# Layer-0 mixture of experts: from all tokens through all experts to dispatched 128-row tiles

### What does this kernel compute?

```python
B*S, D, E, TOPK, FFN = 2048, 128, 8, 2, 448
hn = rms(h, g2).reshape(T, D)
probs = softmax(hn @ w_gate.T)
tv, ti = top_k(probs, TOPK)
tv = tv / sum(tv)
rw = zeros((T, E)).at[arange(T)[:, None], ti].set(tv)
moe = zeros((T, D))
for e in range(E):
    up = silu(hn @ qgroup(w1[e]).T) * (hn @ qgroup(w3[e]).T)
    moe = moe + rw[:, e:e + 1] * (up @ qgroup(w2[e]).T)
return h + moe.reshape(B, S, D)
```

### What was edited?

The dense loop goes. After the routing, VectorE counts the chosen pairs (token, expert), rounds each expert's count up to whole tiles of 128 and gives each pair a slot in one of 39 tiles; a series of one-hot matmuls turns slots into lists of row numbers, and a small table tells each tile's expert. Token rows go to DRAM, GpSimd gathers tile after tile by an indirect DMA, six tiles ahead. TensorE reads the tile's expert number into a register, which addresses the weights. A tile is one f32 transpose, one f32 matmul of 448 columns each for up and gate, four transposes of the hidden values and four down matmuls. Results are scattered to DRAM as one row per pair, fetched back in four groups and added with their weights. The gate and up weights are kept in f32 instead of bf16 and carry their scales, multiplied in where the blocks are rounded; two later multiplications by the scales go. Semaphores that layer 1 shares get higher bases.

```diff
+TILES0 = (2 * B * S + E * (P - 1)) // P
...
-        w1T = RA.cut([P, E * F0 // 2]).bitcast(BF16)
-        w3T = RA.cut([P, E * F0 // 2]).bitcast(BF16)
+        w1T = RA.cut([P, E * F0])
         w2T = RA.cut([P, E, CF, D])
...
+        w3T = QALL[:, AT_W1:AT_W3, :].rearrange("p k d -> p (k d)")[:, 0:E * F0]
...
-            v.tensor_scalar(blocks, blocks, MAGIC, None, ALU.subtract).then_inc(own.sem, own.one())
+            v.scalar_tensor_tensor(blocks, blocks, MAGIC, QS[:, bass.ds(QN * i, QN)].unsqueeze(2).to_broadcast([P, QN, P]),
+                                   ALU.subtract, ALU.mult).then_inc(own.sem, own.one())
...
-        scaled_weights(AT_SMALL, 20)
+        m.n_quant = 1
+        prog["dve"].append(lambda v: v.memset(m.mx[:, :], 0.0).then_inc(s_quant, 1))
+        prog["pe"].append(lambda p: p.wait_ge(s_quant, 1))
...
-        scaled_weights(AT_W2, NGR)
...
-        def experts(kf, w_in, w_gate, w_out, gain, norm, gate, residual, scales=None):
...
-            parts = [m.X3[:, k, :] for k in range(3)] if scales else [XGT[:, :]]
...
-        experts(KF, lambda e, c: w1T[:, e * F0 + c * KF:e * F0 + (c + 1) * KF],
-                lambda e, c: w3T[:, e * F0 + c * KF:e * F0 + (c + 1) * KF],
-                lambda e, c: w2T[0:KF, e, c, :], m.gains[:, 4:5],
-                norm_rms, 4, XIN, scales=(QS[:, AT_W1:AT_W3], QS[:, AT_W3:AT_W2]))
...
+        load("layer0_dispatch", [(tb0, t["const_dispatch0"])])
...
         prog["pool"].append(masks_pool)
+        def place_pairs(v):
...
+            v.tensor_tensor(CH0, SEL[:, 0, :], SEL[:, 1, :], ALU.add).then_inc(s_chosen, 1)
...
+            then(v.tensor_scalar(tiles, a[0][:, NT - 1, :], 1.0 / 128.0, 63.5 / 128.0, ALU.mult, ALU.add))
+            then(v.tensor_scalar(tiles, tiles, MAGIC, MAGIC, ALU.add, ALU.subtract))
...
+            then(v.tensor_scalar(tile, slot, 1.0 / 128.0, -63.5 / 128.0, ALU.mult, ALU.add))
+            then(v.tensor_scalar(tile, tile, MAGIC, MAGIC, ALU.add, ALU.subtract))
+            then(v.scalar_tensor_tensor(lane, tile, -128.0, slot, ALU.mult, ALU.add))
+            for q in range(4):
+                js = slice(8 * q, 8 * q + 8)
+                v.tensor_tensor(LO0[:, js, :], lane[:, js].unsqueeze(2).to_broadcast([P, 8, P]),
+                                iota0.unsqueeze(1).to_broadcast([P, 8, P]), ALU.is_equal).then_inc(s_lo, 1)
+                if q == 0:
+                    then(v.tensor_tensor(HI0, tile.unsqueeze(2).to_broadcast([P, 2 * NT, NS0]),
+                                         iota0[:, 0:NS0].unsqueeze(1).to_broadcast([P, 2 * NT, NS0]), ALU.is_equal))
+                    v.tensor_scalar(HV0[:, :, 0, :], HI0, lane_id0, None, ALU.mult).then_inc(s_hi, 1)
+                    v.tensor_tensor(HV0[:, :, 1, :], HI0, pair_id0.unsqueeze(2).to_broadcast([P, 2 * NT, NS0]), ALU.mult)\
+                        .then_inc(s_hi, 1)
+            v.wait_ge(s_hi, 2)
+            then(v.tensor_tensor(CMP0, end.unsqueeze(1).to_broadcast([P, NS0, E]), tile_no0, ALU.is_le))
+            texp = m.R1[:, 512:512 + NS0]
+            then(v.tensor_reduce(texp, CMP0, AX.X, ALU.add))
+            v.tensor_scalar(TEXP, texp, float(E - 1), None, ALU.min).then_inc(s_listed, 1)
...
+            v.tensor_scalar(FROM0, row, 0.0, None, ALU.max).then_inc(s_listed, 1)
+            v.tensor_tensor(TO0, pair, spare0, ALU.add).then_inc(s_listed, 1)
...
+        def store_rows0(q):
+            q.wait_ge(s_r["normed"], n_rows0)
+            q.dma_start(rows1.rearrange("(t p) d -> p t d", p=P), m.ROUTE_XN.rearrange("p (t d) -> p t d", d=D))\
+                .then_inc(s_rows, 16)
+        prog["sp"].append(store_rows0)
+        def move_pairs(g):
+            g.wait_ge(s_rows, 16)
+            g.wait_ge(s_listed, 3)
+            def gather(j):
+                g.indirect_dma_start(XS0[:, j, :], None, rows1[:, :],
+                                     bass.IndirectOffsetOnAxis(ap=FROM0[:, j:j + 1], axis=0)).then_inc(s_moved[j % 8], 16)
+            def scatter(j):
+                g.wait_ge(ev["summed"].sem, f0["summed"] + j + 1)
+                g.indirect_dma_start(back0[:, :], bass.IndirectOffsetOnAxis(ap=TO0[:, j:j + 1], axis=0),
+                                     XS0[:, j, :], None).then_inc(s_scattered, 16)
+            AHEAD0 = 6
+            for j in range(AHEAD0):
+                gather(j)
+            for j in range(NS0):
+                if j + AHEAD0 < NS0:
+                    gather(j + AHEAD0)
+                scatter(j)
+        prog["pool"].append(move_pairs)
+        def pairs_pe(p):
+            expert = {}
+            def turn_rows(j):
+                p.wait_ge(s_moved[j % 8], 16 * (j // 8 + 1))
+                if j >= 1:
+                    p.wait_ge(ev["group_T"].sem, f0["group_T"] + j)
+                p.transpose(m.TPS[:, 0:P], XS0[:, j, :], m.ident[:, :]).then_inc(ev["group_turned"].sem, 1)
+            def up(j):
+                u = j % 2
+                e = expert[j] = p.value_load(TEXP[0:1, j:j + 1], min_val=0, max_val=E - 1)
+                p.wait_ge(ev["group_T"].sem, f0["group_T"] + j + 1)
+                if j >= 2:
+                    p.wait_ge(ev["silued"].sem, f0["silued"] + j - 1)
+                    p.wait_ge(ev["hidden"].sem, f0["hidden"] + j - 1)
+                for bank, w in ((m.RING, w1T), (m.PS, w3T)):
+                    p.matmul(bank[:, 512 * u:512 * u + F0], XE0[:, u, :], w[:, bass.ds(e * F0, F0)], start=True, stop=True)\
+                        .then_inc(ev["up"].sem, 1)
+            def turn_hidden(j):
+                u = j % 2
+                p.wait_ge(ev["hidden"].sem, f0["hidden"] + j + 1)
+                if j >= 2:
+                    p.wait_ge(s_hidden_kept, j - 1)
+                for c in range(CF):
+                    ins = p.transpose(m.PTP[0:KF, 512 * u + c * P:512 * u + (c + 1) * P], HID0[:, u, c * KF:(c + 1) * KF],
+                                      m.ident[:, :])
+                ins.then_inc(s_hidden_turned, 1)
+            def down(j):
+                u = j % 2
+                e = expert[j]
+                p.wait_ge(s_hidden_kept, j + 1)
+                if j >= 1:
+                    p.wait_ge(ev["summed"].sem, f0["summed"] + j)
+                for c in range(CF):
+                    ins = p.matmul(m.OPS[:, 0:P], HT0[0:KF, u, c * P:(c + 1) * P],
+                                   w2T[0:KF, bass.ds(e, 1), c, :].rearrange("p a d -> p (a d)"),
+                                   start=(c == 0), stop=(c == CF - 1))
+                ins.then_inc(ev["down"].sem, 1)
+            p.wait_ge(s_listed, 3)
+            turn_rows(0)
+            turn_rows(1)
+            up(0)
+            for j in range(NS0):
+                if j + 2 < NS0:
+                    turn_rows(j + 2)
+                if j + 1 < NS0:
+                    up(j + 1)
+                turn_hidden(j)
+                if j:
+                    down(j - 1)
+            down(NS0 - 1)
+        def pairs_act(s):
+            def keep_turned(j):
+                s.wait_ge(ev["group_turned"].sem, f0["group_turned"] + j + 1)
+                if j >= 2:
+                    s.wait_ge(ev["up"].sem, f0["up"] + 2 * (j - 1))
+                s.activation(XE0[:, j % 2, :], m.TPS[:, 0:P], ACT.Identity, scale=m.gains[:, 4:5])\
+                    .then_inc(ev["group_T"].sem, 1)
+            def keep_hidden(j):
+                s.wait_ge(s_hidden_turned, j + 1)
+                if j >= 2:
+                    s.wait_ge(ev["down"].sem, f0["down"] + j - 1)
+                s.activation(HT0[0:KF, j % 2, :], m.PTP[0:KF, 512 * (j % 2):512 * (j % 2) + 512], ACT.Copy)\
+                    .then_inc(s_hidden_kept, 1)
+            keep_turned(0)
+            keep_turned(1)
+            for j in range(NS0):
+                u = j % 2
+                s.wait_ge(ev["up"].sem, f0["up"] + 2 * j + 1)
+                if j >= 2:
+                    s.wait_ge(ev["hidden"].sem, f0["hidden"] + j - 1)
+                s.activation(SG0[:, u, 0:F0], m.RING[:, 512 * u:512 * u + F0], ACT.Silu).then_inc(ev["silued"].sem, 1)
+                if j + 2 < NS0:
+                    keep_turned(j + 2)
+                if j:
+                    keep_hidden(j - 1)
+            keep_hidden(NS0 - 1)
+            for g in range(NG):
+                s.wait_ge(s_back[g], 32)
+                for i in range(GROUP):
+                    t_ = GROUP * g + i
+                    ins = s.activation(YB0[:, 1, t_, :], YB0[:, 1, t_, :], ACT.Copy, scale=WK0[:, 1, t_:t_ + 1])
+                ins.then_inc(ev["group_T"].sem, 1)
+        def pairs_dve(v):
+            own = Own(v, m.own_dve)
+            def keep(j):
+                v.wait_ge(ev["down"].sem, f0["down"] + j + 1)
+                v.tensor_copy(XS0[:, j, :], m.OPS[:, 0:P]).then_inc(ev["summed"].sem, 1)
+            v.scalar_tensor_tensor(X[:, :], XIN[:, :], m.tg[:, 4:5], X[:, :], ALU.mult, ALU.add).then_inc(own.sem, own.one())
+            for j in range(NS0):
+                u = j % 2
```

(224 more changed lines are left out.)

22 lines of the change are left out of this document (11 added, 11 removed).

### What does the profiler show before the change?

One profiled execution on the slowest core, in us unless ns is written; L12 is line 12 of the kernel. 1 busy time (PEld: TensorE's weight loads), 2 busy tenths in 40 slices (PEclk: granted clock), 3 DMA queues, 4 the chain that ended last, 5 costly groups with the idle time before them and its releaser, 6 DMA issues.

```text
span 2534.0 us, 41180 instructions
## 1 busy us (share of the span) xinstructions
PE 1909.1 (75%) x15847; PEld 1512.8 (60%) x16010; DVE 1456.3 (57%) x3171; ACT 870.2 (34%) x1651; POOL 400.4 (16%) x291
## 2 busy tenths in 40 slices
PE   3996787767776699997998375849888888848933
PEld 3885665556565466665777363637566666637722
DVE  5885877666666444443566505654445355447765
ACT  2453433411111223322555024624443444414422
POOL 1111111111111100030111162231010111102200
PEclk9998878777878699998999597969898888869966
DMA  9000000200000000001000511000000000000000
GB/s 219 17 0 1 1 0 0 67 1 0 0 0 0 10 1 0 0 1 37 7 6 2 112 40 44 8 1 1 1 0 0 0 0 0 1 5 8 6 1 17
DMA packets 65604, 38.87 MB, mean 15 GB/s; under 512 B 20247, under 2 KB 61031, under 8 KB 65255
## 3 DMA queue, kind: packets, MB, share of 16 engines
q1 hardware_dynamic: 63975, 34.96, 5.8%
q0 software_dynamic: 1536, 2.62, 0.5%
HBM read 34.17 MB, written 5.51 MB: 16 GB/s over the span
## 4 chain that ended last, share of the span: by engine, by line
PE 50%; DVE 28%; ACT 9%; issue 7%; POOL 3%; DVEq 1%; DMA 1%; SPq 1%; ACTq 0%; POOLq 0%
PE PS L2268 5%; PE PTP L1499 5%; PE RING L2268 3%; PE RING L901 3%; PE RING L1483 3%; PE PTP L2268 3%; PE PS L1487 3%; PE TPS L2268 2%; PE PS L191 2%; DVE rs L361 2%; PE OPS L252 2%; PE RING L235 2%; ACT work_arena L322 2%; PE OPS L2268 2%; PE RING L474 1%
## 5 line engine op out<-in xcount | busy, mean ns | idle before, releaser
L391 POOL TENSOR_TENSOR work_arena<-work_arena,rs 128x1024 f32<-128x1024 f32 (+1 forms) x64 | 109.2, 1707 | 741.1 <-DVE rs L368 567.1
L1536 ACT ACTIVATE work_arena<-RING,QS 112x512 f32<-112x512 f32 x128 | 88.0, 687 | 224.3 <-PE PS L1487 224.3
L252 PE MATMUL OPS<-arena_b,work_arena 128*128 128x128 f32 x896 | 136.2, 317 | 22.4 <-ACT work_arena L306 22.4
L1573 DVE SCALAR_TENSOR_TENSOR work_arena<-PS,QS,work_arena 112x512 f32<-112x512 f32 x128 | 95.8, 750 | 98.6 <-ACT work_arena L1536 98.4
L252 PEld LDWEIGHTS OPS<-arena_b,work_arena 128*128 128x128 f32 x896 | 126.2, 226 | 41.3 <-ACT work_arena L306 28.1
L901 PE MATMUL RING<-xT,arena_b 128*128 128x128 f32 x1024 | 138.6, 293 | 4.8 <-ACT xT L283 3.6
L901 PEld LDWEIGHTS RING<-xT,arena_b 128*128 128x128 f32 x1024 | 131.3, 208 | 8.7 <-ACT xT L283 5.4
L1483 PE MATMUL RING<-work_arena,arena_a 128*112 128x512 bf16 x384 | 108.7, 393 | 29.5 <-DVE work_arena L1573 18.4
L2599 POOL TENSOR_TENSOR arena_b<-work_arena,arena_b 128x256 f32<-128x256 f32 x64 | 54.6, 879 | 479.5 <-ACT work_arena L2410 479.5
L1499 PEld LDWEIGHTS PTP<-arena_a,work_arena 112*128 112x128 f32 x1024 | 118.5, 192 | 2.8
L1499 PE MATMUL PTP<-arena_a,work_arena 112*128 112x128 f32 x1024 | 118.9, 275 | 0.0
(11 more groups left out here) (484 smaller groups left out, 4562.8 us busy)
## 6 DMA issues: line engine op xcount, KB each, us to landing
arena_a<-in_L_ffn_w SPq DMA_DIRECT2D x2, 1792.0 KB, 20.7
cx<-in_ctx SPq DMA_DIRECT2D x48, 64.0 KB, 1.8
expert_rows<-in_const_zeros SPq DMA_DIRECT2D x1, 2048.0 KB, 18.5
arena_b<-in_L_ffn_experts_inter SPq DMA_DIRECT2D x1, 2048.0 KB, 10.9
arena_a<-in_L_ffn_experts_out SPq DMA_DIRECT2D x8, 256.0 KB, 4.9
work_arena<-expert_rows SPq DMA_DIRECT2D x8, 256.0 KB, 4.7
arena_a<-in_L_ffn_w SPq DMA_DIRECT2D x8, 224.0 KB, 7.7
arena_b<-in_L_xattn_W_fused SPq DMA_DIRECT2D x1, 1088.0 KB, 5.6
```

Of the source, the lines that this page charges most:

```text
L252: ins = p.matmul(m.OPS[:, 0:128], l, r, start=(k == 0), stop=(k == len(mats) - 1))
L391: g.tensor_tensor(Pv, Pv, bk(rs), ALU.mult).then_inc(ev["probs"].sem, 1)
L1536: s.activation(m.SG[0:kf, c % 2, :], src, ACT.Silu, scale=scales[0][0:kf, 4 * e + c:4 * e + c + 1])\
L1573: v.scalar_tensor_tensor(m.UTE[0:kf, e % 2, c, :], m.PS[0:kf, (c % 2) * 512:(c % 2) * 512 + 512], scales[1][0:kf, 4 * e + c:4 * e + c + 1] ...
```

### What were the times without the change?

| what | value |
|---|---|
| median of 3 runs | 2535.22 us (2533.79 to 2538.8) |
| profiled execution | 2535.61 us, its span 2534.0 us |
| TensorE busy (matmul) | 1909.1 us, 75% of the span |
| VectorE / ScalarE / GpSimd busy | 1456.3 / 870.2 / 400.4 us |
| chain that ended last | PE 50%, DVE 28%, ACT 9%, issue 7%, POOL 3% |
| mean granted clock of TensorE | 0.853 of full speed |

### Faster or slower?

Run time went down by 5.7%.

The time fell from 2536.42 us to 2388.63 us (medians of four runs each). The ratio is 0.9426, with a 95% interval of 0.9398 to 0.9455. The profiled execution took 2387.37 us.

A forecast was written before the change was run, and what follows sets the result against it. TensorE was taken to set the pace in layer 0's experts; listing 27, tiles 175 and return 22 us sum to 224 against about 320, a gain of some 96: 2439 us, range 2405 to 2492.

The forecast's parts named there:

- What bounds the stretch: Layer 0's experts: TensorE sets the pace; GpSimd's two indirect DMAs, about 2.5 us a tile, stay behind it.
- The price of a tile: Layer 0's dispatched experts: 4.0 us of TensorE, taken as 4.5 us a tile; thirty-nine tiles make 175 us.
- The allowance for semaphores and the register read: In each tile, semaphores and reading the expert's number, which no row prices, raise 4.0 us to 4.5 us.
- The listing: Between router and first gathered rows of layer 0: listing the pairs takes 38 us, of which 27 are new.
- The return: Behind the tiles of layer 0: the return through DRAM takes 22 us, as in layer 1.
- The rounding of the weights: Scaling inside the rounding slows 16 instructions by perhaps 0.4 us each, while two products go: nothing net.
- The strongest way to the other side: Register read drains TensorE before every tile: 7.5 us a tile, 293 us of tiles, time 2557 us; chance of slower 0.06.

### Why the gain was larger than forecast

**The main cause of the gain** is that TensorE passes 39 x 128 rows through one expert each in place of 2048 rows through eight. The stretch of matmuls went from 316.2 to 117.9 us, 198.3 us less, and the pieces around it took back 53.5 us: 26.5 in the listing, 13.5 in the return, 13.5 before the router. The rest of the program is 4.1 us shorter, which is within what single executions differ by there. The other part of the change, f32 weights with merged scales, gains nothing: put into the dense kernel alone it took 2567.3 us, against 2536.1, and its stretch of matmuls 339.9 us. At the same f32 weights, then, dispatch has 30% of the rows (39 x 128 of 8 x 2048) and takes 35% of the time (117.9 of 339.9 us).

**What bounds the stretch: right.** TensorE was forecast to set the pace, with GpSimd's two indirect DMAs a tile behind it. It is busy for 117.3 of 119 us, at a granted clock of 0.98, and GpSimd for 72. The lead of six tiles is what makes this so: with three the tile took 10.2 us in place of 2.95, and the whole kernel 2649.2 us.

**The price of a tile: wrong, and this is the step that failed.** The forecast took 4.5 us a tile, 175 us in all; a tile takes 2.95 us. It multiplied the mean duration of a short f32 row, 276 ns, by nine instructions: four down matmuls, four transposes of the hidden values, one of the rows, 2.5 us. In the chain these add 0.89, 0.44 and 0.11 us, 1.44 us together. A row's mean is the time that one pass is under way; in a filled queue the next pass starts long before it ends. With the four hidden transposes done twice a tile took 3.38 us, 0.43 us more: 0.11 us a pass, and not 273 ns. This was 1.04 of the 1.55 us by which a tile was forecast too long. The two matmuls of 448 columns were forecast at 1.5 us and take 1.51, by luck of the method: the row's mean of 539 ns for one pass of 320 columns was read as a whole matmul, which is two passes.

The numbers for the right price lay in the trace of the kernel before. The chain through layer 1's experts, which are dispatched in the same way (start us, us, what):

```profile
1465.15 1.34 PE RING L1974 x4
1466.49 1.08 PE PS L1974 x4
1467.57 2.82 PE PTP L1983 x24
```

Twenty-four down passes, of the rows whose means are 276 and 279 ns, took 2.82 us: 0.118 us each. The row that was used says nearly the same when its busy time, 15.7 us, is divided by its 128 passes: 0.12 us. The Trainium skill has the reason in "TensorE: Matmul & The Clock Gate", section "Step-by-step: what each phase is for": the drain of one matmul overlaps the fill of the next, so a stream of them costs far less apiece than a single one. The traces agree, with 0.11 to 0.12 us between passes of 276 ns.

**The allowance for semaphores and the register read: wrong, it is nothing.** It was 0.5 us a tile, 19 us in all, the rest of the miss in a tile. With each tile's expert fixed in the program, and no register read, the tile took 2.95 us as before and the kernel 2386.6 us against 2388.6. The kernel keeps two tiles in flight, and the chain through a tile shows no wait of TensorE.

**The listing: right.** 27 us new were forecast; 26.5 were measured, although the masks of layer 1 now run on GpSimd at its start: one instruction of VectorE took 2.04 us beside them, and 0.29 us in a run where it came behind them.

**The return: a little over.** 22 us were forecast; 17.6 were measured, of which 4.1 were there before in another form.

**The rounding of the weights: wrong, it costs.** It was forecast at nothing net: 0.4 us more for each of 16 instructions, against the two products that go. The fused multiplication made VectorE's instruction 1092 ns long in place of 627, 7.4 us in all, in a stretch where VectorE stands in the chain; with the scales left out of it the kernel took 2375.7 us, 13 us less, of which what exceeds the 7.4 is only in part explained. The two products that went, 3.9 and 2.8 us of VectorE, brought the chain only some 3 us nearer. The remaining 2 us ahead of the router are 16 normalisations, 5.8 us in place of 3.2, while GpSimd works on the masks. The 13.5 us of this execution are the most that was seen: in three others with the same code up to there the piece was 4.8 to 9.6 us longer than before, and the rest of the program 1 to 3 us longer.

**The strongest way to the other side** was a register read that drains TensorE before each tile, with 2557 us. With each tile's expert fixed in the program a tile took the same 2.95 us, so no such drain shows here.

Together: the tiles were forecast 57 us too long (175 against 117.9), the return 4.4 and the listing 0.5. Not forecast at all were the 13.5 us lost before the router and the 4.1 us gained behind the stage. The sum, 57 + 4.4 + 0.5 - 13.5 + 4.1, is 52 to 53 us, the distance between the gain of about 96 us that was forecast and the 148.9 us of the spans.

### What carries over to other kernels?

Price matmuls by the chain in a filled stretch or, a little too high, by busy time over count, and not by the mean of a row: short f32 passes of 276 ns followed each other every 0.11 us, and their busy time over the count was 0.13 us. Count the instructions of a row too, since an f32 matmul stands there as two and a transpose as one. When work is dispatched through DRAM, size the lead by the whole round (copy, scatter, gather, landing): with three tiles ahead in place of six each tile took 7.2 us more, for the round stood open and TensorE's clock fell as well.

### What did the runs show of the hardware that was not expected?

- A register read from SBUF in TensorE's queue, once in a tile of 2.95 us, left no gap: 2.95 us with it and without it.
- The same pair of f32 matmuls, up and gate, took 1.51 us in the filled queue and 3.35 us where TensorE had waited some 5 us for rows before each tile; the granted clock of the two stretches was 0.98 and 0.69. The gate matmul of such a tile took 1.49 us in place of 0.75, twice as long, as at the lower level of 1.2 GHz; the four down matmuls behind it took 0.91 us, as in the filled queue (0.89), so the clock had risen again within the tile.
- VectorE's 16 normalisations of 128x128 took 3.2 us with GpSimd idle and 5.8 us with GpSimd working on 128x1024 masks. They followed each other every 0.2 us until the one that started at 855.30 us: it took 2.02 us in place of 0.28, beside a GpSimd instruction from 855.34 to 857.24. With the scales left out of the rounding, GpSimd's first mask instruction began only beside the last of the 16, and they took 3.2 us. The Trainium skill, "SBUF — State Buffer", section "Who interferes with whom", says that these two engines share a pair of ports; the slowdown fits that, and no run here shows that it is the ports.
